# Centred output weights, clears moved from GpSimd to ScalarE, and a rearranged order around the blocks and the last pages

## The diff under test

The set-up's two large clears and the product of the decay with C leave GpSimd: ScalarE writes the zeros in four pieces, VectorE makes the product, and the exponential is made in two halves. The output weights are centred over the channels once, so that the projected rows have mean zero; the shift (nb) and its product are gone, and a block's logits are made by one product instead of two. The weights are prepared from pair 2 on instead of pair 4 (W_AT). The first gate product and the first input product of the blocks stand earlier, the first four pages are turned and their weights fetched before the last block's output product. The sort is dealt out as four tiles a block in blocks 7 to 11 and three in blocks 12 to 14. The groups of roots are of four pages from page 48 on, made in a ring of four, the last but one at twice the pace, and a page is finished by a list (F_AT): up to two pages for each activation from page 48 on.

```diff
-ROOTS = (0, 8, 16, 24, 32, 40, 48, 56, 64, 68, NPOS)
+ROOTS = (0, 8, 16, 24, 32, 40, 48, 52, 56, 60, 64, 68, NPOS)
+NRING = 4
...
-                    sp.wait_ge(S["tb_zero"], 2)
+                    sp.wait_ge(S["tb_zero_act"], 2)
...
-                    sp.wait_ge(S["tb_zero"], 3)
+                    sp.wait_ge(S["tb_zero_act"], 4)
...
 def x2(k):
-                    pe.wait_ge(S["b_evac"], 2 * NP)
+                    pe.wait_ge(S["b_evac"], 2 * (NP - 1))
...
             for k in range(NBLK):
+                if k == NBLK - 1:
+                    pe.wait_ge(S["c_gate"], NH * NBLK)
+                    turn(0)
                 project(k)
...
             pe.wait_ge(S["w_c"], 9)
-            pe.wait_ge(S["c_gate"], NH * NBLK)
-            turn(0)
-            pe.wait_ge(S["c_z"], NT)
-            pe.wait_ge(S["c_lg"], NBLK)
+            pe.wait_ge(S["c_z"], NT - TB)
+            pe.wait_ge(S["c_lg"], NBLK - 1)
             for j in range(NPOS + 2):
+                if j == 2:
+                    pe.wait_ge(S["c_z"], NT)
+                    pe.wait_ge(S["c_lg"], NBLK)
...
+            def clear(n):
+                table = (t_reg, o_reg)[n // 2]
+                af(table[:, 2048 * (n % 2):2048 * (n % 2 + 1)], zero.broadcast_to([P, 2048]), ACT.Copy)\
+                    .then_inc(S["tb_zero_act"], 1)
+
+            act.wait_ge(S["consts"], 9)
+            clear(0)
+            act.wait_ge(S["tb_dve"], 5)
+            af(sc[:, 256:1280], sc[:, 256:1280], ACT.Exp).then_inc(S["tb_act"], 1)
             act.wait_ge(S["tb_dve"], 6)
-            af(pw, pw, ACT.Exp).then_inc(S["tb_act"], 1)
+            af(sc[:, 1280:2304], sc[:, 1280:2304], ACT.Exp).then_inc(S["tb_act"], 1)
...
             evac(0)
             for h in range(NH):
                 first_tap(0, h)
+            clear(1)
             for k in range(NBLK):
                 if k + 1 < NBLK:
                     evac(k + 1)
+                if k == 0:
+                    clear(2)
+                    clear(3)
...
 def normalise(k):
-                act.wait_ge(S["c_nb"], k + 1)
-                    af(z_rows[:, t, 0:DM], out_tile(k, j), ACT.Identity, bias=nb[:, t:t + 1],
-                       scale=kk[:, t:t + 1]).then_inc(S["c_z"], 1)
+                    af(z_rows[:, t, 0:DM], out_tile(k, j), ACT.Copy, scale=kk[:, t:t + 1]).then_inc(S["c_z"], 1)
...
-            for j in range(NPOS + LAG):
+            for j in range(F_AT[-1] + 1):
...
-                if j >= LAG:
-                    finish(j - LAG)
+                for t in range(NPOS):
+                    if F_AT[t] == j:
+                        finish(t)
...
+            dve.wait_ge(S["tb_act"], 4)
+            table(v.tensor_tensor(osrc[:, :, :], flat(pw_f).rearrange("p s t -> p t s"),
+                                  cpar.rearrange("p (a h) n -> p a (h n)", a=1).broadcast_to([P, L, NH * NST]), ALU.mult))
...
-            v.tensor_copy(x_ext[:, 0:DM], ident[:, :]).then_inc(S["g_x"], 1)
+            v.tensor_scalar(x_ext[:, 0:DM], ident[:, :], 1.0 / DM, None, ALU.subtract).then_inc(S["g_x"], 1)
+            v.tensor_reduce(row_mean, w_ext[:, :, 0:DM], AX.X, ALU.add).then_inc(S["g_row"], 1)
...
+            v.tensor_scalar(row_mean, row_mean, -1.0 / DM, None, ALU.mult).then_inc(S["g_row"], 1)
...
+            v.tensor_tensor(w_ext[:, :, 0:DM], w_ext[:, :, 0:DM], row_mean.rearrange("p (h a) -> p h a", a=1)
+                            .broadcast_to([P, NH, DM]), ALU.add).then_inc(S["g_ext"], 1)
...
 def shift_and_logits(k):
-                for n in range(2):
-                    t = TB * k + 2 * n
-                    ins = v.tensor_tensor(logits[:, :, t:t + 2].rearrange("p e t -> p t e"), out_pair(k, n)[:, :, DM:XW],
-                                          kk[:, t:t + 2].rearrange("p (t a) -> p t a", a=1).broadcast_to([P, 2, NE]),
-                                          ALU.mult)
-                ins.then_inc(S["c_lg"], 1)
+                at = 1024 + 1024 * (k % 2)
+                raw = banks[:, at:at + 1024].rearrange("p (n x) -> p n x", n=2)[:, :, 0:2 * XW]
+                v.tensor_tensor(logits[:, :, cols].rearrange("p e (n j) -> p n j e", n=2),
+                                raw.rearrange("p n (j w) -> p n j w", j=2)[:, :, :, DM:XW],
+                                kk[:, cols].rearrange("p (n j a) -> p n j a", n=2, a=1).broadcast_to([P, 2, 2, NE]), ALU.mult)\
+                    .then_inc(S["c_lg"], 1)
-                v.scalar_tensor_tensor(out=nb[:, cols], in0=mv[:, cols, 0], scalar=-1.0, in1=kk[:, cols], op0=ALU.mult,
-                                       op1=ALU.mult).then_inc(S["c_nb"], 1)
...
             for k in range(3):
                 for h in range(NH):
                     gather(k, h)
-            gate_mul(0)
+                if k == 0:
+                    gate_mul(0)
             for k in range(NBLK):
...
+                if k == NBLK - 1:
+                    dve.wait_ge(S["w_c"], 9)
+                    for j in range(WS):
+                        fetch(j)
                 moments(k)
...
-                for n in range(NR - 2):
-                    step = 4 * (j - ROOTS[n + 1]) + m - 3
-                    if 0 <= step <= RT_STEPS:
-                        row_root(n, step)
+                for n in range(NR - 1):
+                    rate = 1 if n < NR - 2 else 2
+                    for step in range(rate * (4 * (j - ROOTS[n + 1]) + m - 3), rate * (4 * (j - ROOTS[n + 1]) + m - 2)):
+                        if 0 <= step <= RT_STEPS:
+                            row_root(n, step)
...
-            for ap in (kpad, toep, leave):
-                g.memset(ap, 0.0).then_inc(S["tb_zero"], 1)
-            pool.wait_ge(S["params_in"], 16 * NPAR)
-            pool.wait_ge(S["tb_act"], 3)
-            for h in range(NH):
-                g.tensor_tensor(osrc[:, :, NST * h:NST * h + NST], pw_f[:, h, :, :].rearrange("p n t -> p t n"),
-                                cpar[:, h, :].rearrange("p (a n) -> p a n", a=1).broadcast_to([P, L, NST]), ALU.mult)\
-                    .then_inc(S["tb_pool"], 1)
+            g.memset(kpad, 0.0).then_inc(S["tb_zero"], 1)
...
-                if 7 <= k < 13:
-                    sort_rows(0, 3 * (k - 7), 3 * (k - 6))
-                elif k == 13:
-                    sort_rows(0, 18, 20)
-                    sort_rows(1, 0, 1)
-                elif k > 13:
-                    sort_rows(1, 3 * k - 41, 3 * k - 38)
+                if 7 <= k < 12:
+                    sort_rows(0, 4 * (k - 7), 4 * (k - 6))
+                elif 12 <= k < NBLK - 1:
+                    sort_rows(1, 3 * (k - 12), 3 * (k - 11))
...
-            sort_rows(1, 7, 20)
+            sort_rows(1, 9, 20)
...
-LAG = 14
+F_AT = []
+for n in range(NR):
+    for t in range(ROOTS[n], ROOTS[n + 1]):
+        F_AT.append(max(ROOTS[n + 1] + 6, F_AT[t - 1] + 1 if 0 < t < 48 else F_AT[t - 2] + 1 if t else 0))
 G_AT = 6
-W_AT = 4
+W_AT = 2
```

More of the change, by code:

```diff
@@ L116, in build @@
         outb = small[:, 116:117]
+        zero = small[:, 117:118]
+        row_mean = small[:, 118:120]
         in_b_sb = small[:, 0:4]
@@ L136, in build @@
         kk = sb("kk", [P, NT])
-        nb = sb("nb", [P, NT])
-        mv_d = [late[:, 1152 + 16 * r:1168 + 16 * r].rearrange("p (m s) -> p m s", s=2) for r in range(3)]
-        norm = [late[:, 1200 + 40 * r:1240 + 40 * r].rearrange("p (i m) -> p i m", i=5) for r in range(3)]
+        mv_d = [late[:, 1504 + 16 * r:1520 + 16 * r].rearrange("p (m s) -> p m s", s=2) for r in range(NRING)]
+        norm = [late[:, 1344 + 40 * r:1384 + 40 * r].rearrange("p (i m) -> p i m", i=5) for r in range(NRING)]
         stats_d = late[:, 1320:1344].rearrange("p (m s) -> p m s", m=LOAD)
@@ L232, in build @@
         S = {n: sem(n) for n in (
-            "params_in", "params_late", "consts", "tb_act", "tb_dve", "w3_s", "w3_t", "w3_c", "a_tmp", "a_add", "tb_zero", "tb_zero_dve", "tb_pool", "tb_place_toep", "tb_place_enter", "tb_place_leave", "tb_place_decay",
+            "params_in", "params_late", "consts", "tb_act", "tb_dve", "w3_s", "w3_t", "w3_c", "a_tmp", "a_add", "tb_zero", "tb_zero_dve", "tb_zero_act", "tb_place_toep", "tb_place_enter", "tb_place_leave", "tb_place_decay",
             "xT_in0", "xT_in1", "a_x1", "a_mm", "a_evac", "a_conv", "a_silu", "a_tr",
-            "b_s", "b_y", "b_h", "b_d0", "b_evac", "g_in", "g_cen", "g_x", "g_mm", "g_ext",
+            "b_s", "b_y", "b_h", "b_d0", "b_evac", "g_in", "g_cen", "g_x", "g_mm", "g_row", "g_ext",
             "cT_in0", "cT_in1", "c_x2", "c_gate", "c_ytr", "c_mul", "c_xb", "c_out",
-            "c_st", "c_ag", "c_u", "c_k", "c_nb", "c_lg", "c_z",
+            "c_st", "c_ag", "c_u", "c_k", "c_lg", "c_z",
             "r_dve", "r_exp", "r_pe", "r_cst", "r_sinv", "fill_in", "unused", *(f"scat{b}" for b in range(NB)),
@@ L331, in _ @@
             pe.wait_ge(S["w3_s"], NH)
-            pe.wait_ge(S["consts"], 8)
+            pe.wait_ge(S["consts"], 9)
             for h in range(NH):
@@ L436, in project @@
```

(95 more changed lines are left out.)

## The program it belongs to

```python
def attn(x):                                 # x: 32 x 256 x 128
    xp = x @ in_proj_w.T + in_proj_b         # 512 wide
    x1, x2 = split(xp, 2)                    # 256 each
    u = silu(causal_depthwise_conv(x1, 4 taps) + conv_b)
    dt, A = exp(log_dt), exp(A_log)          # 256, 256 x 16
    dA, dB = exp(dt[:, None] * A), dt[:, None] * B_param
    # h = dA * h + dB * u_t ; y_t = sum_n h * C, over 256 steps
    return (ys * silu(x2)) @ out_proj_w.T + out_proj_b

def ffn(x):
    h = layernorm(x) * ln_gamma + ln_beta
    shared = silu(h @ q(shared_w1).T) @ q(shared_w2).T     # q: ternary, scaled by the row's mean |w|
    probs = softmax(h @ router_w.T)                        # 8 experts
    e = argmax(probs)
    return shared + max(probs) * (silu(h @ q(expert_w1[e]).T) @ q(expert_w2[e]).T)

x = layernorm(x + attn(x))
x = layernorm(x + ffn(x))
```

## The kernel as it stood

| | before |
|---|---|
| median of 3 runs | 426.78 us |
| the profiled execution: its own time, its span | 428.12 us, 426.3 us |
| TensorE matmul busy | 346.2 us (81%) |
| VectorE busy | 323.4 us (76%) |
| ScalarE busy | 252.2 us (59%) |
| GpSimd busy | 224.0 us (53%) |
| mean granted clock of TensorE | 0.935 |
| last matmul ends at | 401.0 us |

### Its profile

How to read it: one execution, slowest core, us unless ns; L and a number is a source line. 1 busy time by engine, 2 the same in 40 slices (tenths; PEclk the granted TensorE clock), 3 DMA queues, 4 the chain that set the end, 5 groups by cost and what they waited for, 6 DMA issues and landing times.

```text
span 426.3 us, 8358 instructions
## 1 busy us (share of the span) xinstructions
PE 346.2 (81%) x2621; PEld 255.4 (60%) x2621; DVE 323.4 (76%) x1078; ACT 252.2 (59%) x483; POOL 224.0 (53%) x230
## 2 busy tenths in 40 slices
PE   0857999909999979999896749799999999999600
PEld 0313433304444437687685539699999999999600
DVE  8899999973488778999997845847867867777820
ACT  1454999973555547989877536225565565656520
POOL 9425656654010000214678687877777745455671
PEclk9986999967999999999999988989999999999955
DMA  4013764408531002121121151133233222211110
GB/s 104 6 43 64 152 117 89 111 25 234 219 158 73 3 1 76 49 75 51 51 82 56 34 120 58 53 102 90 77 95 106 78 70 77 58 57 38 43 52 18
DMA packets 46972, 32.65 MB, mean 77 GB/s; under 512 B 26721, under 2 KB 39777, under 8 KB 46929
## 3 DMA queue, kind: packets, MB, share of 16 engines
q1 hardware_dynamic: 41168, 18.07, 18.4%
q0 software_dynamic: 5184, 13.78, 9.0%
q10 hardware_dynamic: 576, 0.27, 0.3%
HBM read 16.23 MB, written 13.77 MB: 70 GB/s over the span
## 4 chain that ended last, share of the span: by engine, by line
PE 35%; POOL 12%; DVE 7%; issue 4%; ACT 2%; DMA 1%; POOLq 0%; SPq 0%; DVEq 0%; ACTq 0%
PE bank L504 7%; PE bank L501 7%; PE bank L515 7%; PE bank L518 6%; POOL sorted_rows L1283 6%; POOL out L1303 3%; PE bank L446 2%; PE bank L426 2%; POOL kk L1262 2%; PE bank L491 2%; PE bank L444 1%; DVE work L882 1%; DVE stats L1044 1%; DVE work L874 1%; POOL t_reg L1267 1%
## 5 line engine op out<-in xcount | busy, mean ns | idle before, releaser
L1303 POOL DMA_INDIRECT out<-u_reg,e_reg x71 | 68.3, 962 | 41.8 <-ACT u_reg L693 31.5
L685 ACT ACTIVATE u_reg<-bank 128x512 f32<-128x512 f32 x71 | 42.3, 597 | 63.4 <-PE bank L504 61.7
L1283 POOL DMA_INDIRECT sorted_rows<-t_reg,slot x64 | 63.8, 998 | 18.9 <-issue 18.8
L1226 POOL TENSOR_TENSOR work<-work 128x512 f32<-128x512 f32 x32 | 41.1, 1305 | 31.6 <-DVE work L764 20.0
L1262 POOL TENSOR_TENSOR kk<-var_a,half_neg 128x4 f32<-128x4 f32 x16 | 16.5, 1031 | 70.2 <-DVE var_a L1053 70.1
L1113 DVE SCALAR_TENSOR_TENSOR u_reg<-e_reg,bank 128x128 f32<-128x128 f32 x71 | 24.5, 346 | 31.7 <-PE bank L518 27.7
L501 PE MATMUL bank<-u_reg 128*128 128x128 f32 x284 | 44.7, 281 | 3.3 <-ACT u_reg L679 3.3
L504 PE MATMUL bank<-u_reg 128*128 128x128 f32 x284 | 45.2, 283 | 2.2 <-DVE u_reg L1106 2.1
L515 PE MATMUL bank<-u_reg 128*128 128x128 f32 x284 | 43.7, 277 | 0.0
L518 PE MATMUL bank<-u_reg 128*128 128x128 f32 x284 | 43.4, 275 | 0.0
L342 PE MATMUL bank<-work,w_in 128*128 128x512 f32 x64 | 34.5, 665 | 9.3 <-DVE work L764 9.1
(11 more groups left out here) (194 smaller groups left out, 765.3 us busy)
## 6 DMA issues: line engine op xcount, KB each, us to landing
work<-xT SPq DMA_DIRECT2D x32, 256.0 KB, 3.1
sorted_rows<-o_reg POOLq DMA_DIRECT2D x6, 786.0 KB, 4.4
e_reg<-sorted_rows SPq DMA_DIRECT2D x71, 65.5 KB
out<-u_reg,e_reg POOLq DMA_INDIRECT x71, 2.2
t_reg<-t_reg SPq DMA_DIRECT2D x8, 128.0 KB, 3.4
work<-ew SPq DMA_DIRECT2D x8, 128.0 KB, 4.5
t_reg<-ew SPq DMA_DIRECT2D x1, 1024.0 KB, 9.1
sorted_rows<-t_reg,slot POOLq DMA_INDIRECT x64
```

The costliest lines, as they stand in the source:

```text
L685: af(hs[j % 4], bank[2 + j % 3][:, :], ACT.Silu).then_inc(S["d_act"], 1)
L1226: g.tensor_tensor(acc[k % 3][h], acc[k % 3][h], tmp[h], ALU.add).then_inc(S["a_add"], 1)
L1283: g.indirect_dma_start(sorted_rows, bass.IndirectOffsetOnAxis(ap=slot[:, t:t + 1], axis=0), z_rows[:, t, :], None).then_inc(S[f"scat{b}"], 16)
L1303: g.indirect_dma_start(out, bass.IndirectOffsetOnAxis(ap=zs[j % ZN][:, DM:DM + 1].bitcast(I32), axis=0), yt[j % YR], None).then_inc(S[f"d_ ...
```

## Timing with the edit

Run time went down by 2.9%.

| | before | after |
|---|---|---|
| median, same chip | 427.44 us (4 runs) | 414.39 us (4 runs, 413.38 to 415.75) |
| the profiled execution: its own time, its span | 428.12, 426.3 us | 413.38, 411.5 us |
| VectorE's two small multiplications of the set-up | 5.48 us | 0.48 us |
| first scan of the states starts | 99.56 us | 91.80 us |
| first tile of the sort | 206.03 us | 195.06 us |

The ratio is 0.9712 (95% interval 0.9676 to 0.9749): 13.0 us by the medians. The two profiled executions lie 14.8 us apart, 1.8 us more than the medians, since the trace after is the fastest of its four runs and the trace before one of the slower ones. Three traces of the experiments, whose code is the changed kernel's up to there, start the first scan at 92.5 to 92.8 us and the first tile of the sort at 196.4 to 196.7 us, so differences of 1 to 2 us between single traces are not to be leaned on.

The account below looks back on a forecast made before the run. VectorE was taken to bound the kernel until the states begin, GpSimd's sort from there. 426.8 - 12 (set-up and blocks) - 5 (tail) + 1 (ScalarE) = 411 us, 8 times in 10 between 403 and 419.

Parts of the forecast that it names:

- The clears: Set-up: two 128x128 VectorE multiplications, 5.48 us while GpSimd clears, would run at their own speed, about 5 us back.
- The rest of the set-up: Set-up: 1.3 us back for a product, as much for a copy; moved product's 1.2 us repaid by halved exponential; net 6.5 us.
- ScalarE's clears: Set-up: the four clears go to ScalarE while it waits for VectorE's tables.
- The blocks: Blocks: VectorE loses 3 us, 2 us and 1 us of work and wait; sort some 5 us earlier, 12 us with set-up.
- the five sorts: Blocks: five more sorts ahead of the last block's root, same number ahead of the page, which moves by 12 us only.
- turning pages ahead: Blocks, second batch: turning pages ahead brings nothing, since the page TensorE lacks moves by the 12 us and no more.
- The tail: Tail: small groups finished two at a time let GpSimd enter TensorE's end about four scatters less behind, 5 us.
- ScalarE's fuller pages: Tail: ScalarE then has 1.7 us of work per page of 1.8, which may cost 1 us.
- The 431 us named for a slower time: Set-up and blocks: ScalarE's clears delay the convolution by the set-up's gain, last blocks held 6 us longer; slower 0.03.

## Looking back

### Why the prediction was right, and where a step of it was not

**The main cause is the set-up.** The change takes two clears of 128x4096 and one product off GpSimd at the start. With the whole set-up put back the kernel took 422.9 us instead of 414.4 us: 8.5 of the 13.0 us. With the two clears alone put back it took 419.4 us, so 5.0 of the 8.5 us are theirs. The second cause is the tail: with the old groups and the old finishing order the kernel took 419.7 us, 5.3 us more.

**The clears: right.** I forecast that two 128x128 multiplications on VectorE would fall from 5.48 us to their own speed and give back about 5 us. They take 0.48 us together, and the first scan with the clears on GpSimd starts at 96.8 us, without them at 91.8 us (92.5 to 92.8 us in three other traces with the new set-up). It is not a wait for data, since nothing read there is cleared: with the clears on GpSimd the two multiplications start at 5.54 and 5.75 us, and the second ends at 11.06 us, 0.16 us behind the end of GpSimd's second clear. On this the Trainium skill, page "SBUF — State Buffer", section "Who interferes with whom", says that VectorE and GpSimd share a pair of ports, that one instruction holds it to its end, and that VectorE's tensor_scalar can need it. By that rule, the trace agrees: a multiplication that takes 0.28 us without the clears took 5.31 us and ended with the clear.

**The rest of the set-up: right in kind, sized a little low.** I took 1.3 us back for a product that had run at 2.54 us instead of 1.22 us beside GpSimd, as much for a copy, and let the halved exponential pay for the product that moves to VectorE. The product now runs in 1.22 us and the copy in 0.18 us instead of 1.48 us; the moved product costs 1.96 us, not 1.2 us, and the 1.98 us for which VectorE had waited on the exponential are gone. That is 4.9 + 1.3 + 1.3 + 2.0 - 2.0 = 7.5 us. My own terms had come to 7.6 us, and I entered 6.5 us. The first scan moved by 7.8 us, the end by 8.5 us. The same section of the Trainium skill's "SBUF — State Buffer" has VectorE instructions with two inputs in SBUF contend with GpSimd's reads; the 2.54 us beside GpSimd's product agree.

**ScalarE's clears cost nothing, as forecast.** Four clears of 1.9 us stand where ScalarE had waited: it had stood idle for 7.95 us up to 13.8 us and for 7.70 us up to 36.7 us, and stands idle for 4.90 us up to 29.1 us now. The first scan came earlier by all that VectorE gained.

**The blocks: the step that failed.** I expected 5 us from VectorE's lighter blocks (the items that I named came to 6 us), with the set-up a sort that begins 12 us earlier, and the pages of the second batch earlier by the same 12 us, since the sort on GpSimd would stay the limit. The first sorted tile came 11.0 us earlier, 3.2 us of it in the states and blocks (2.6 us in other traces of the same code). But the root of the last block came only 4.3 us earlier (251.0 to 246.8 us), and the pages of the second batch were turned only 8.2 us earlier. Two things took the lead away between the first sorted tile and that root, which lie 45.0 us apart before and 51.7 us apart now. Five more tiles are sorted ahead of the root, about 6.3 us at 1.26 us each. And three scatters on the way take 2.06 us instead of 1.03 us, 3.1 us in all: VectorE's lighter work lets its 128x1024 gate product begin 0.05 us ahead of them instead of 0.1 us behind. Against that, 2.6 us of waits for VectorE are gone from the row of sorts, which had not been without a break, as I had read it. With VectorE's old work put back none of these scatters is long, and the last root stands at 248.5 us; a trace of the new work that begins its sort 2.9 us earlier has it at 248.7 us. So the blocks' 5 us were about 3 us, and those were gone before the last root.

With that root late, the sort was no longer what TensorE waited for: the routing of the last batch, which follows the root on VectorE, held TensorE for 4.77 us. I had counted the five sorts (6 us), and dismissed them because the number of sorts ahead of the page stays the same; two chains ran nearly level, and I followed one. With the sort dealt out as before and the first pages turned behind the last block again, the last root came 3.5 us earlier, the page became the limit again, and the turning stood at 269.8 us all the same, the end at 412.4 us. That turning pages ahead brings nothing was therefore right; with the dealing alone put back the kernel took 420.4 us, 6 us more, because TensorE then stood 8.93 us at pages that were not sorted yet.

**The tail: right.** I forecast 5 us from GpSimd reaching the end of TensorE's work less far behind. From the last matmul to the last scatter it was 16.3 us before and is 11.4 us now. Ten scatters are left there instead of 13, each 1.26 us.

**ScalarE's fuller pages: priced at 1 us, they cost about nothing.** From the turning to the last matmul TensorE took 121.4 us with two finishes per page and 121.2 us in the run with the old finishing order. The 1.7 us that this stretch lost against the kernel before (123.1 us) have another source, which I had not foreseen: TensorE's stretch at about half the clock behind the wait for the page (0.61 between 278 and 282 us) is gone.

**The sum.** Forecast 12 + 5 - 1 = 16 us, 411 us. In the two traces 8.2 + 1.7 + 4.9 = 14.8 us; by the medians 13.0 us, 414.4 us. By the runs that undo one part, the set-up gives 8.5 us, the tail 5.3 us, VectorE's lighter blocks 1.5 us, and the new dealing and turning together cost 2.0 us: 13.3 us, of which the last two are within the uncertainty. That the total came within 3 us is in part luck: a set-up sized 2 us low and 1 us charged for ScalarE in vain made up for part of what the blocks and the dealing did not bring. The 431 us named for a slower time do not follow from the terms given with it: no gain in the set-up and 6 us for the late blocks make 432.8 us, with the tail and its price 428.8 us.

### What to carry to other kernels

A small instruction with an absurd duration is worth more than a long one with its normal duration: look at what the neighbouring engine does in the same microseconds, and move that work, not the small instruction. When two chains end nearly together, price both after the change; what is moved ahead for one may stand ahead of the other. An instruction moved forward in an engine's program brings its wait with it: turning the pages early needed the sort to be early, cost 6 us without it, and brought nothing with it. Work taken off one engine also changes which of two neighbours starts first: 0.1 us here made three scatters 1 us longer each, and that was worth as much as the work saved.

### What the runs showed of the hardware

The small multiplications were held over two clears, not over one: with the clears on GpSimd they started at 5.54 and 5.75 us, GpSimd's first clear ended at 7.45 us and the second began at about that time, and neither multiplication ended before 10.9 us. VectorE's own clear of 128x4096 took 3.47 us both with a clear of that size on GpSimd beside its last 1.3 us (before) and without one (after).

A scatter by GpSimd whose tile was ready took 2.06 to 2.08 us wherever VectorE's product of two 128x1024 operands in SBUF had started 0.04 to 0.06 us ahead of it (18 times in six traces), and 1.03 us where the product started 0.1 us behind it (six times in two traces). The long ones ended 0.9 us behind the product. The order of the two starts goes with it every time; what holds the scatter is not shown.
